# A graph layer on one core: term rows stored beside zeros, chunk loads in batches of four, fewer waits

### What is the reference?

```
h = maximum(layernorm(x), 0)
e_feat = concatenate([h[src], h[dst], edge_attr], -1)   # 96 wide
v = relu(e_feat @ W1 + b1) @ W2 + b2                    # 96 -> 64 -> 32
x_cand = segment_max(v, dst, num_segments=12500)
out = x + maximum(x_cand, h)
```

### What was edited?

The term row of a node is stored 128 wide, 64 zeros and then the term, with one row of zeros more at the end. Read from an offset of 0 it is [zeros, term], from an offset of 64 it is [term, next row's zeros], so one transfer fills all 128 partitions of term_ring, both diagonal blocks and the zeros beside them; the memset of term_ring goes. The location and keep rows are laid out in DRAM so that those of four chunks stand side by side, and half the ring (four chunks) is loaded by one set of seven transfers (1 loc, 4 term, 1 keep, 1 end) in place of 20, once the last chunk of that half has been picked. Attributes come for two chunks in one transfer and are copied by one instruction. Many waits between TensorE, ScalarE and VectorE that other waits imply are left out. (The diff, cut.)

```diff
+FOUR = RING // 2
-    term_dram = nc.dram_tensor("term_rows", (NP_ROWS, HID), F32, kind="Internal").ap()
-    loc_dram = nc.dram_tensor("loc_rows", (C, CE), BF16, kind="Internal").ap()
-    keep_dram = nc.dram_tensor("keep_rows", (C, CE), BF16, kind="Internal").ap()
+    term_dram = nc.dram_tensor("term_rows", (NP_ROWS + 1, 2 * HID), F32, kind="Internal").ap()
+    term_blocks = bass.AP(term_dram.tensor, 0, [[HID, 2], [2 * HID, NP_ROWS], [1, 2 * HID]])
+    loc_dram = nc.dram_tensor("loc_rows", (2, C, ANY), BF16, kind="Internal").ap()
+    keep_dram = nc.dram_tensor("keep_rows", (Q, C, 2 * P), BF16, kind="Internal").ap()
...
-        term_stage = best[:, 0:T * HID].rearrange("p (t k) -> p t k", k=HID)
+        term_rows = best[:, 0:2 * T * HID].rearrange("p (t k) -> p t k", k=2 * HID)
+        term_stage = term_rows[:, :, HID:2 * HID]
...
-            def load_aux(s, slot):
+            def load_aux(s, half, count):
+                lo = FOUR * half
+                hi = lo + count
+                sp.dma_start(loc_ring[:, lo:hi, :].rearrange("p c e -> p (c e)"),
+                             loc_dram[:, bass.ds(s, count), :].rearrange("r c e -> r (c e)").unsqueeze(1)
+                             .broadcast_to([2, WIN, count * ANY])).then_inc(s_aux[half], 16)
+                for slot in range(FOUR):
+                    first = sp.value_load(firsts[0:1, bass.ds(s + min(slot, count - 1), 1)], min_val=0, max_val=N - 1)
+                    sp.dma_start(term_ring[:, lo + slot, :], term_blocks[:, bass.ds(first, WIN), :]
+                                 ).then_inc(s_aux[half], 16)
+                sp.dma_start(keep_ring[:, lo:hi, :].rearrange("p c n -> p (c n)"),
+                             keep_dram[:, bass.ds(s, count), :].rearrange("q c n -> q (c n)").unsqueeze(1)
+                             .broadcast_to([Q, D, count * 2 * P])).then_inc(s_aux[half], 16)
+                sp.dma_start(end_ring[:, lo:hi, :],
+                             end_dram[bass.ds(s, count), :].rearrange("c (p k) -> p c k", p=P)
+                             ).then_inc(s_aux[half], 16)
...
+            sp.wait_ge(S["zeros_ready"], 2)
                 sp.dma_start(term_dram[a * P:z * P, :].rearrange("(t p) k -> p t k", p=P),
-                             term_stage[:, a:z, :]).then_inc(S["term_stored"], 16)
+                             term_rows[:, a:z, :]).then_inc(S["term_stored"], 16)
...
+            load_aux(0, 0, FOUR)
+            load_aux(FOUR, 1, FOUR)
+            def turn(i, n):
+                sp.wait_ge(S["pick_ready"], i * RING + (RING * n - FOUR))
+                load_aux(i * RING + RING * n, 0, FOUR)
+                sp.wait_ge(s_gather[RING - 1], i * TURN + n * TURN)
+                load_idx(i * (RING * COLS) + (n + 1) * (RING * COLS), (n + 1) % 2)
+                sp.wait_ge(S["pick_ready"], i * RING + RING * n)
+                load_aux(i * RING + (RING * n + FOUR), 1, FOUR)
...
                 pe.wait_ge(S["edge_hot_ready"], i * RING + v + 1)
-                pe.wait_ge(s_aux[slot], (i + v // RING) * AUX + AUX)
...
                 pe.wait_ge(S["ends_split"], i * RING + v + 1)
-                pe.wait_ge(S["end_hot_ready"], i * RING + v + 1)
-                if later(i, v):
-                    pe.wait_ge(S["best_done"], i * RING + v)
...
-            nc.vector.memset(term_ring[:], 0.0).then_inc(S["blocks_ready"], 1)
...
                 if b == 2:
                     nc.vector.memset(best[:, T * HID:SPLIT], 0.0)
+                    dve.wait_ge(S["h_stored"], EVEN)
+                    nc.vector.memset(term_rows[:, 0:T // 2, 0:HID], 0.0).then_inc(S["zeros_ready"], 1)
...
             def place_edges(i, v):
-                dve.wait_ge(s_aux[v % RING], (i + v // RING) * AUX + AUX)
-                if later(i, v - 1):
-                    dve.wait_ge(S["hid_sum"], i * RING + v - 1)
+                if v % FOUR == 0:
+                    dve.wait_ge(s_aux[v % RING // FOUR], (i + v // RING) * AUX + AUX)
```

More of the change, by code:

```diff
@@ L98, in gnn_layer @@
         end_stage = sb("end_stage", [P, 2, CE], BF16)
-        zeros = sb("zeros", [WIN, HID])
+        zeros = sb("zeros", [WIN + 1, 2 * HID])
         ident = sb("ident", [P, P])
@@ L156, in gnn_layer @@
             base_step fall_done keep_staged end_staged loc_staged stage_pad zeros_ready term_stored
-            chunk_begun feat_turned feat_t_ready edge_hot_ready end_hot_ready hid_sum hid_ready val_sum val_ready
+            chunk_begun feat_turned feat_t_ready edge_hot_ready hid_sum hid_ready val_sum val_ready
             run_ready ends_turned ends_ready ends_split pick_ready best_done best_zero
@@ L164, in gnn_layer @@
         s_gather = [sem(f"gathered{r}") for r in range(RING)]
-        s_attr = [sem(f"attr_in{r}") for r in range(AHEAD)]
+        s_attr = [sem(f"attr_in{n}") for n in range(AHEAD // 2)]
         s_idx = [sem(f"idx_in{n}") for n in range(2)]
-        s_aux = [sem(f"aux_in{r}") for r in range(RING)]
+        s_aux = [sem(f"aux_in{n}") for n in range(2)]
         s_x = [sem(f"x_in{n}") for n in range(2)]
@@ L185, in gnn_layer @@
         NBD = 4 + 2 + 2 + 2 * Q
-        AUX = 16 * 5
+        AUX = 16 * (3 + FOUR)
         TURN = 16 * COLS
@@ L303, in _ @@
                 sp.wait_ge(S["keep_staged"], b + 1)
-                sp.dma_start(keep_dram[b * P:b * P + r, :],
-                             keep_stage[0:r, b % 2, :, :].rearrange("p q c -> p (q c)")).then_inc(s_staged_out[b % 2], 16)
+                sp.dma_start(keep_dram[:, b * P:b * P + r, :].rearrange("q r c -> r q c"),
+                             keep_stage[0:r, b % 2, :, :]).then_inc(s_staged_out[b % 2], 16)
                 sp.wait_ge(S["end_staged"], b + 1)
@@ L308, in _ @@
                 sp.wait_ge(S["loc_staged"], b + 1)
-                sp.dma_start(loc_dram[b * P:b * P + r, :], loc_stage[0:r, b % 2, :]).then_inc(s_staged_out[b % 2], 16)
+                for a in range(2):
+                    sp.dma_start(loc_dram[1 - a, b * P:b * P + r, :], loc_stage[0:r, b % 2, ANY * a:ANY * a + ANY]
+                                 ).then_inc(s_staged_out[b % 2], 16)
             sp.wait_ge(S["zeros_ready"], 1)
-            sp.dma_start(term_dram[T * P:NP_ROWS, :], zeros[:]).then_inc(S["term_stored"], 16)
+            sp.dma_start(term_dram[T * P:NP_ROWS + 1, :], zeros[:]).then_inc(S["term_stored"], 16)
+            sp.wait_ge(S["zeros_ready"], 2)
             for a, z in h_parts:
@@ L322, in _ @@
             sp.wait_ge(S["firsts_in"], 16)
-            sp.wait_ge(S["blocks_ready"], 3)
             for n in range(2):
-                sp.wait_ge(s_staged_out[n], 48 * ((NB + 1 - n) // 2))
+                sp.wait_ge(s_staged_out[n], 64 * ((NB + 1 - n) // 2))
             sp.wait_ge(S["term_stored"], 16 * (1 + len(h_parts)))
[L327 to L351, removed]
+            load_aux(0, 0, FOUR)
[7 more added lines that the diff above has]
+                load_aux(i * RING + (RING * n + FOUR), 1, FOUR)
+            turn(0, 1)
+            with sp.Fori(0, (C // RING - 2) // 2) as k:
+                for n in range(2):
+                    turn(k * 2, 2 + n)
+            sp.wait_ge(S["pick_ready"], C - C % RING - FOUR)
+            load_aux(C - C % RING, 0, C % RING)
+            sp.wait_ge(S["best_done"], 1)
             sp.wait_ge(S["flag_ready"], 1)
@@ L378, in _ @@
             nc.gpsimd.iota(place_i[:], pattern=[[0, 1]], base=0, channel_multiplier=1).then_inc(S["const_ready"], 1)
-            pool.wait_ge(S["blocks_ready"], 3)
+            pool.wait_ge(S["blocks_ready"], 2)
             for a in range(2):
@@ L453, in turn_features @@
                 pe.wait_ge(s_gather[slot], turn * (16 * COLS) + 16 * COLS)
-                pe.wait_ge(S["attr_set"], i * RING + v + 1)
-                if later(i, v):
-                    pe.wait_ge(S["feat_t_ready"], i * RING + v)
+                if not later(i, v):
+                    pe.wait_ge(S["attr_set"], 1)
                 for c in range(4):
@@ L478, in first_layer @@
                 pe.wait_ge(S["feat_t_ready"], i * RING + v + 1)
-                if later(i, v):
-                    pe.wait_ge(S["hid_ready"], i * RING + v)
                 pe.matmul(ps_hid[:], w1_blk[:], feat_t[:, two, :], start=True, stop=False, skip_group_check=True)
                 pe.wait_ge(S["edge_hot_ready"], i * RING + v + 1)
-                pe.wait_ge(s_aux[slot], (i + v // RING) * AUX + AUX)
                 pe.matmul(ps_hid[:], term_ring[:, slot, :], edge_hot[:, two, :, :].rearrange("p b c -> p (b c)"),
@@ L489, in second_layer @@
                 pe.wait_ge(S["hid_ready"], i * RING + v + 1)
-                if later(i, v):
-                    pe.wait_ge(S["val_ready"], i * RING + v)
                 for r in range(2):
@@ L500, in turn_ends @@
                 pe.wait_ge(S["run_ready"], i * RING + v + 1)
-                if later(i, v):
-                    pe.wait_ge(S["ends_split"], i * RING + v)
                 for b in range(2):
@@ L570, in _ @@
```

(55 more changed lines are left out.)

### Where does the old version spend its time?

How to read it: one execution, slowest core, us unless ns; L and a number is a source line. 1 busy time by engine, 2 the same in 40 slices (tenths; PEclk the granted TensorE clock), 3 DMA queues, 4 the chain that set the end, 5 groups by cost and what they waited for, 6 DMA issues and landing times.

```text
span 4121.1 us, 41726 instructions
## 1 busy us (share of the span) xinstructions
PE 2397.4 (58%) x7428; PEld 1251.8 (30%) x7428; DVE 1291.3 (31%) x3352; ACT 953.9 (23%) x2054; POOL 3080.8 (75%) x3253
## 2 busy tenths in 40 slices
PE   2655656656565565555555655655555555556555
PEld 1333323323333333333233323323333332223223
DVE  6422322332232223223222322323232222322324
ACT  3322222222222222222222222222222222222221
POOL 6777777777777777777777777777777777777775
PEclk9777776677777777777777777777777777777777
DMA  6422232223222222222322232222223223222321
GB/s 162 79 51 50 46 53 49 50 48 52 49 48 52 50 49 48 52 50 48 51 51 49 48 52 50 48 51 50 50 47 52 50 47 51 51 50 46 53 44 26
DMA packets 492276, 216.50 MB, mean 53 GB/s; under 512 B 228951, under 2 KB 490138, under 8 KB 492261
## 3 DMA queue, kind: packets, MB, share of 16 engines
q0 software_dynamic: 103680, 53.11, 15.3%
q1 hardware_dynamic: 278965, 110.39, 10.0%
q10 hardware_dynamic: 109616, 52.85, 4.5%
HBM read 207.12 MB, written 8.90 MB: 52 GB/s over the span
## 4 chain that ended last, share of the span: by engine, by line
POOL 68%; issue 23%; DMA 4%; DVE 2%; PE 2%; SPq 1%; POOLq 0%; ACT 0%; DVEq 0%
POOL feat L401 68%; DMA feat<-h_rows,idx 4%; PE ps_feat L459 1%; DVE keep_stage L764 0%; SPq L232 0%; POOLq L398 0%; DVE feat L901 0%; PE ps_spare L470 0%; POOLq L399 0%; DVE edge_hot L760 0%; DVE best L249 0%; DVE best L711 0%; DVE end_stage L772 0%; DVE best L721 0%; DVE best L736 0%
## 5 line engine op out<-in xcount | busy, mean ns | idle before, releaser
L401 POOL DMA_INDIRECT feat<-h_rows,idx x3224 | 3064.2, 950 | 1001.6 <-issue 962.0
L459 PE MATMUL ps_feat<-ident,feat 128*128 128x128 f32 x1612 | 391.9, 390 | 1617.3 <-DMA feat<-h_rows,idx 1617.3
L841 DVE TENSOR_TENSOR best<-ps_picked,best 32x64 f32 x1612 | 356.0, 221 | 2440.9 <-PE ps_picked L516 2422.5
L459 PEld LDWEIGHTS ps_feat<-ident,feat 128*128 128x128 f32 x1612 | 257.1, 196 | 1700.7 <-issue 1690.1
L481 PE MATMUL ps_hid<-feat_t,w_blk 128*128 128x512 f32 x806 | 667.7, 926 | 13.2 <-ACT feat_t L638 13.2
L638 ACT COPY feat_t<-ps_feat 128x512 f32<-128x512 f32 x403 | 236.2, 586 | 1730.6 <-PE ps_feat L459 1729.6
L628 ACT ACTIVATE hidden<-ps_hid,b_col 128x512 f32<-128x512 f32 x403 | 277.0, 687 | 1072.8 <-PE ps_hid L484 1066.1
L484 PE MATMUL ps_hid<-edge_hot,term_ring 128*128 128x512 f32 x806 | 513.3, 725 | 9.9 <-DVE edge_hot L814 9.9
L516 PE MATMUL ps_picked<-end_hot,ends 128*128 128x256 f32 x1612 | 470.7, 440 | 1.1 <-DVE ends L828 0.9
L516 PEld LDWEIGHTS ps_picked<-end_hot,ends 128*128 128x128 f32 x1612 | 356.0, 306 | 282.7 <-issue 277.6
L493 PE MATMUL ps_val<-hidden,w_blk 128*64 128x256 f32 x1612 | 422.2, 620 | 0.6 <-ACT hidden L628 0.6
(11 more groups left out here) (93 smaller groups left out, 325.9 us busy)
## 6 DMA issues: line engine op xcount, KB each, us to landing
attr_ring<-edge_attr_in ACTq DMA_DIRECT2D x403, 128.0 KB
feat<-h_rows,idx POOLq DMA_INDIRECT x3224
loc_ring<-loc_rows SPq DMA_DIRECT2D x403, 128.0 KB
keep_ring<-keep_rows SPq DMA_DIRECT2D x403, 64.0 KB
term_ring<-term_rows SPq DMA_DIRECT2D x806, 16.0 KB
end_ring<-end_rows SPq DMA_DIRECT2D x403, 2.0 KB
term_rows<-best SPq DMA_DIRECT2D x3, 896.0 KB, 5.8
idx<-src_cols_in SPq DMA_DIRECT2D x51, 32.0 KB, 1.8
```

The source lines that it names most:

```text
L401: nc.gpsimd.indirect_dma_start(feat[:, slot, k, 0:D], None, h_dram, bass.IndirectOffsetOnAxis(ap=idx[:, v % (2 * RING), k:k + 1].bitcast(U ...
L459: mm = pe.transpose(ps_feat[:, to:to + P], feat[:, slot, 2 * c:2 * c + 2, :].rearrange("p a k -> p (a k)"), ident[:])
L841: mm = nc.vector.tensor_tensor(col, ps_pick[D * q:D * q + D, WIN * q:WIN * q + WIN], col, ALU.max)
```

### How fast was the old version?

| | before |
|---|---|
| median of 3 runs | 4121.35 us (4121.27 to 4124.03) |
| profiled execution, time | 4122.9 us |
| profiled execution, span | 4121.1 us |
| GpSimd (POOL) busy | 3080.8 us (75%) |
| TensorE (PE) busy | 2397.4 us (58%) |
| VectorE (DVE) busy | 1291.3 us (31%) |
| ScalarE (ACT) busy | 953.9 us (23%) |
| DMA moved | 216.50 MB in 492276 packets |

### What was expected?

The prediction took GpSimd's gathers to bound the kernel. An earlier start (minus 1 us) and a stall (plus 3 us) summed to 4123 us, 8 times in 10 between 4112 and 4137 us.

### Faster or slower?

The kernel needs nearly the same time, 0.46% more.

The changed kernel takes 4141.31 us (median of 8 runs, 4139.12 to 4143.17), the kernel before in the same comparison 4121.92 us: a ratio of 1.0046, 95% interval 1.0035 to 1.0057. It is slower by 19 us, and the time is 4 us above the top of the predicted range.

A forecast was written before the change was run, and what follows sets the result against it.

The forecast's parts named there:

- The gathers bound the kernel: Whole kernel: GpSimd's 3,224 gathers, one every 1.25 us or so, fill about 4,035 us, nearly the whole span.
- The start comes 1 us earlier: Opening chain: a 0.91 us memset leaves VectorE, so the first gather may come about 1 us earlier.
- A stall at the start of 0 to 6 us, say 3: Start: chunk 0's loads come 10 to 16 us later against GpSimd's slack, so GpSimd stalls 0 to 6 us.
- The longer term stores: Start: stores of term rows double their bytes and delay the loads queued behind them by 4 to 8 us.
- The larger first set of loads: Start: chunk 0 must wait for seven transfers, most of them larger, which costs 6 to 8 us.
- the 10 us assumed: Start: slack of about 10 us, from TensorE freeing slot 1 at 109.25 to GpSimd needing it near 120 us.
- The strongest way to slower: Start: doubled term stores, 6.4 MB, delay the first chunk by over 20 us; GpSimd stalls beyond its slack, about 4133 us.
- In the main loop they are worth nothing: Main loop: four-chunk loads, dropped waits and doubled attribute copies lie beside the gathers and change the time by nothing.
- VectorE's timing could move the total by several us either way: Gathers: single ones vary, and other traffic or VectorE's timing against them can move the total several us either way.

### Why was the prediction wrong?

The kernel is slower by 19 us (4141.3 against 4121.9 us, ratio 1.0046) for two causes of about the same size, both on GpSimd's line of 3,224 gathers. First, GpSimd stalls once for 9.1 us near 124 us, because chunk 0 must wait for a set of loads for four chunks. Second, 148 and not 96 gathers of the loop take 1.00 us or more, nearly all because VectorE's edge placement holds them up, worth 9.1 us. Moving the reload of x behind the first loads took the first away (ratio 1.0022, the stall 1.3 us). Also putting waits back that hold TensorE's turn of a chunk back by 0.2 us took the second away (1.0001, 4120.7 us, the long gathers' excess 11 us and not 24). Only both together put the time outside the range: with the stall alone, or the longer gathers alone, the ratio was about 1.002, some 4130 us.

- **"The gathers bound the kernel": right.** GpSimd holds 68% of the chain before and after, and every microsecond of the loss is found as idle time (9.0 us) or busy time (9.7 us) of the gathers.

- **The start comes 1 us earlier: right in kind.** The first gather went at 29.68 and not 30.20 us, 0.5 us earlier.

- **A stall at the start of 0 to 6 us, say 3: the mechanism was right, a term was mis-sized.** The longer term stores were put at 4 to 8 us and measured 5.9 (the chunk loads begin at 105.32 and not 99.44 us). The larger first set of loads was put at 6 to 8 us and measured 17, the term that failed here: from its first transfer to the first edge placement 23.3 us and not 6.3, of which the four term transfers take 13.2 us to be issued. The estimate had added up the issue times of single transfers before (0.6 to 1.2 us); in the larger set one of the four term transfers takes 5.8 us to issue and another 2.0. The slack was larger than the 10 us assumed, 14 us (slot 1 free at 109.25 us, the gather that needs it at 123.34), and 22.9 less 14 is the stall. The strongest way to slower was named as this stall, at over 20 us of delay; it came, with 22.9 us, but most of it by the first set of loads and not by the longer stores that were named for it.

- **"In the main loop they are worth nothing": wrong, and this is the main step that failed.** The loads, dropped waits and attribute copies are off the path as durations, but they set when the edge placement runs against the gathers. An edge placement (VectorE's comparison that makes a one-hot tile) that starts in the last 0.3 us before a gather lengthens it by 0.08 to 0.19 us on average. In over half of the chunks it follows TensorE's turn (its transpose of the chunk's gathered features) by 5.0 us. That is four gather periods of 1.25 us, so its place within a period is that of the turn. Before, six chunks in eight had their own loads beside their last gather and turned 2.9 to 4.5 us after it, spread over the whole period. With loads for four chunks, four in eight turn at one lag. With the waits dropped this lag is 1.48 us, just ahead of a gather: 193 placements start in the last 0.3 us against 118, and 148 of the 193 are of these four chunks. With loads for four chunks but the old waits the lag is 1.65 us, just behind the start of a gather, and the long gathers' excess is no more than before (13.5 against 15.2 us, ratio 1.0018, the stall alone). The 0.17 us act in the second chunk of each set of four, whose excess they take from 0.8 to 9.8 us. In the first chunk of each set the placement mostly comes 3.6 us behind the turn and collides with either lag (8.1 us, and 9.1 with the old waits, against 3.2 before), so that part is of the larger loads; the chunks that turn late have fewer collisions than before in return. The prediction did say that VectorE's timing could move the total by several us either way, but it gave this no term in the sum and no chance of its own, and it measured 9 us.

- **The cause of the long gathers is VectorE's instruction, not DMA traffic.** With only the form of the placement changed, from a comparison with a column as scalar (0.46 us) to one of two tensors (0.67 us), the kernel before went to a ratio of 1.010 and the changed one to 1.017, and the long gathers' excess from 15 to 52 and from 24 to 74 us. Nothing else was edited.

- **What the Trainium skill says of it.** Its page "SBUF — State Buffer", section "Who interferes with whom", states that VectorE and GpSimd share a pair of ports to SBUF, which a VectorE instruction in one of its two-port modes holds until its end, and names `tensor_scalar` among those that can take it. The trace agrees for the placement as it is: when it begins just ahead of a gather the gather is longer, by 0.26 us at most, and when it begins 0.5 to 0.6 us into one, the placement takes about 0.65 us and not 0.46. A gather does not keep the placement out for its whole length, though: one that begins up to 0.4 us into a gather takes its usual 0.46 us. Of `tensor_tensor` with both inputs in SBUF the page says that it contends with GpSimd's reads alone, and that descriptor generation needs writes, as an inference. Here gathers of the loop took up to 1.47 us beside it, so whatever a gather needs of the ports, that form holds it too. Gathers do read their row numbers from a tile in SBUF; whether it is this read that waits was not tried.

What stays open: why four term transfers of 64 KB take 13 us to issue. The crowded start is not the reason: with the reload of x moved away they took 13.5 us, and in the middle of the loop of the changed kernel, at 2079 us, they take 13.1 us too. That they stand behind the location load, now of 512 KB, is a guess that was not tried. And how much of the second cause the dropped waits would bring without the larger loads was not tried.

### What carries over to other kernels?

Where one engine's stream sets the time, work that is off its path can still cost: look at which instructions of other engines overlap the start of its instructions and whether those are longer, before calling a change free. A change that makes the rest of the kernel more regular can turn an average number of collisions into a fixed bad phase, or a good one; here waits worth 0.17 to 0.2 us of TensorE's time decided about 9 us. And when loads are batched, price the first batch as a whole set landing, from its first issue to its first use, against the slack that the first use has.

### What did the runs show of the hardware that was not expected?

- A gather instruction on GpSimd (0.94 us undisturbed) is held up when VectorE's edge placement begins in the last 0.3 us before it: by 0.19 us on average where the placement starts 0.1 to 0.2 us before the gather, with a placement of 0.46 us, and by 0.39 us with one of 0.67 us. In four traces, both forms in both kernels, the excess is the time from the gather's start to the placement's end less 0.13 us, where the placement starts about 0.1 us or more ahead. This fits a gather that needs something 0.13 us after its start and waits until the placement ends. A placement of 0.46 us that starts less than 0.04 us ahead, or up to 0.35 us behind the gather's start, left the gather at 0.94 us; so did the comparison with an operand in PSUM (0.68 us) and the copy of run ends out of PSUM (0.42 us). The scan (0.69 us) left no trace of its own either.
- The two forms of the placement differ once a gather runs. One of 0.46 us (`tensor_scalar`) that begins 0.40 to 0.49 us into a gather lengthens it by 0.04 to 0.12 us: the gather's excess is then the time from its start to the placement's end less 0.82 us. One that begins 0.50 to 0.70 us into it leaves the gather alone and is itself held: it ends 1.19 us after the gather's start, wherever it began, and lasts up to 0.69 us (some 30 and 50 such placements in the kernels before and after). The form of 0.67 us (`tensor_tensor`) does neither: it keeps its length, and so does the gather.
- Semaphore waits that have long been met, standing behind the awaited one, still cost time on TensorE: the turn began 0.17 to 0.2 us later with two of them behind the gathers' wait (1.65 to 1.68 against 1.48 us), and not at all later with one that the trace shows at an earlier matmul (1.45 us).
- DMA loads of one queue go with a later landing of another's gathers: in the changed kernel chunks without such loads beside their last gather turned 1.48 us after it, those with them 3.5 to 4.8 us after it. In the kernel before it was other chunks that had no loads, and those turned early (1.65 us).
